# Attention of a ViT tower: scores and turned scores interleaved on four row groups, values as four products on four column groups

## The chip, the cores and the metric

The kernel runs on one core of a Trainium2 chip. The metric is the device time of one execution in microseconds: the median of 3 runs of the kernel before, all of them given. Every stage of the model runs in one launch, one after the other, and the change touches one of them.

## The reference, cut to what matters

The reference is a small vision model: a tokenizer, an attention over the image's tokens and 196 shared ones, a soft mixture of experts, a second mixing layer and a switch layer. Only the attention is touched. The queries that reach the output are those of the 257 own tokens of an image (256 patches and one class token), the keys are 257 + 196 = 453, there are 4 images and 12 heads of 16 channels:

```python
xt = jnp.concatenate([x, broadcast(sc_token)], axis=1)         # 257 + 196 rows
q, k, v = split((xt @ W_qkv).reshape(B, N1, 3, H, Dh))
attn = jax.nn.softmax(jnp.einsum('bhqd,bhkd->bhqk', q, k) * scale, axis=-1)
out = jnp.einsum('bhqk,bhkd->bhqd', attn, v)[:, :N]
return out @ W_proj + b_proj                                     # h = h + this
```

All of it is in fp32.

## The kernel before

The attention stage (`stage_attn`) is written engine by engine: each engine's instructions stand in the order of the code, and semaphores join them. It works through 12 chunks n; a chunk is one image b = n // 3 and four of its heads (c = n % 3). Each head has its 16 channels in its own 32 partitions (`QUAD`) of the query tile `qt` and the key tile `kt`, so a product over one head uses 32 of TensorE's 128 rows, a row group. PSUM (`ps`) has eight banks.

The softmax needs the maximum of each query's scores. So each chunk is computed twice:

- `scores(n, i)` (L650, matmul L657), four times a chunk: for two heads q the scores of 128 queries by 453 keys, one head in bank 0 and one in bank 1, on row groups i % 2 * 2 + q. It waits for `maxed`, as the banks must have been read. On VectorE, `negmax` (L856, L862) takes the negated maximum of both banks in one reduction (128 x 906 elements to 128 x 2).
- `max_rows(n)` (L661, L668) turns the maxima of the chunk into rows with the help of the identity (bank 7), and VectorE's `less_max` (L865, L867) adds them to the queries: `qa`, where a spare channel of each head now holds the negated maximum.
- `scores_t(n, i)` (L672, L683), four times a chunk: the turned scores, keys by 256 queries less the maximum, for two heads and two tiles u of keys, four products, in banks 2 and 3 or 4 and 5 by turns. The two heads (row groups i // 2 * 2 + q) are those of half a chunk, and i % 2 tells which two of the four tiles of keys (128, 128, 99 and 99 rows). ScalarE's Exp (L825) makes `pt` of them, one of four buffers.
- `values(n, i)` (L687, L701), four times a chunk: `pt` times the values, two tiles of keys u for two heads q. The output of a head is 32 partitions of bank 6, a column group of the array, so the four products lie on two column groups, two on each, one after the other. A spare channel of the values is one, so the sums of the softmax come with it.
- ScalarE copies bank 6 out (`oc`, L832); VectorE turns it, takes the reciprocal of the sums (L891, L893), GpSimd widens them (`widen`, L569), VectorE turns them back and multiplies (L908, L910): `ot`. GpSimd copies the column of the class token in and out (`cls_in`, `clso`).
- After the last chunk of an image, `project(b)` (L705, L710) multiplies by the output weights, VectorE adds it to `h` (L937) and normalizes the rows for the next stage (L917 to L931).

An fp32 product appears in the trace as two matmuls and two weight loads (two passes); the order of the program below shows it as one. The order around the change is that of the loop at L764: in a step (n, i), TensorE issues `scores(n + 1, i)`, `scores_t(n, i)`, then `values(n, i - 1)`; after four steps `max_rows(n + 1)` and `values(n, 3)`. Scores thus run four steps ahead of the turned ones. VectorE's loop (L884) has a maximum in each step, with the reciprocal after the first, the division after the third, and `less_max` at the end. Ahead of the loop (L729 to L762) the scores of chunk 0 stand between the last products of queries, keys and values, then come the class token's scores (L750: 12 products on four column groups), `max_rows(0)`, three filler matmuls (L84) and four transposes (L761).

Of the kernel before, what the change touches and what calls it, by code (L numbers as in the profile page):

```python
# [16 lines left out]
P = 128  # L17
B = 4
D = 192
DC = 2  # L20
DK = D // DC
NP_ = 256
# [4 lines left out]
QUAD = 32  # L27
# [479 lines left out]
def stage_attn(k, a):  # L507
    nc, ps = k.nc, k.ps
    with ExitStack() as st:
# [42 lines left out]
        with nc.Block() as block:  # L552
# [8 lines left out]
            def _(pool):  # L561
# [11 lines left out]

                for n in range(CHUNKS):
                    b, c = n // HC, n % HC
                    for i in range(4):
                        g, t = i // 2 * 2, i % 2 * 2
                        s, kr = 4 * n + i, P if i % 2 == 0 else 99
                        if s == 0:
                            pool.wait_ge(pct_r, 2)  # L580
                        if s >= 4:
                            pool.wait_ge(pv, s - 3)
# [4 lines left out]
                        if i == 0 and n >= 1:  # L587
                            widen(n - 1)
                    pool.wait_ge(oc_r, n + 1)
                    pool.tensor_copy(clso[:, b, c:c + 1], oc[:, n % 2, NP_:L]).then_inc(clso_r, 1)  # L590
                    if n >= HC and n % HC == 1:
                        done = slice(JT * (n // HC - 1), JT * (n // HC))
                        pool.wait_ge(next_squares, n // HC)
                        pool.tensor_tensor(k.rs[:, done], k.vd[:, done], k.half[:, done], ALU.pow
                                           ).then_inc(next_rstd, 1)
                widen(CHUNKS - 1)

            @block.tensor
            def _(pe):
# [50 lines left out]
                def scores(n, i):  # L650
                    b, c, j = n // HC, n % HC, i // 2
                    if 4 * n + i >= 1:
                        pe.wait_ge(maxed, 4 * n + i)
                    for q in range(2):
                        g = i % 2 * 2 + q
                        row = slice(QUAD * g, QUAD * (g + 1))
                        mm = pe.matmul(ps[:, q, 0:NK], qt[row, c, b, j * P:(j + 1) * P], kt[row, c, b, :],  # L657
                                       start=True, stop=True)
                    mm.then_inc(score, 1)

                def max_rows(n):  # L661
                    pe.wait_ge(maxed, 4 * n + 4)
                    if n >= 1:
                        pe.wait_ge(qa_r, n)
                    if n >= 4 and n % HC == 1:
# [6 lines left out]
                def scores_t(n, i):  # L672
                    b, c, s = n // HC, n % HC, 4 * n + i
# [4 lines left out]
                    for u in range(2):  # L678
                        at, kr = K_TILES[i % 2 * 2 + u]
                        for q in range(2):  # L680
                            g = i // 2 * 2 + q
                            row = slice(QUAD * g, QUAD * (g + 1))
                            mm = pe.matmul(ps[0:kr, 2 + s % 2 * 2 + q, u * NP_:(u + 1) * NP_],  # L683
                                           kt[row, c, b, at:at + kr], qa[row, n % 2, :], start=True, stop=True)
                    mm.then_inc(scored_t, 1)

                def values(n, i):  # L687
                    b, c, s = n // HC, n % HC, 4 * n + i
                    pe.wait_ge(exped, s + 1)
                    pe.wait_ge(cls_in, s + 1)  # L690
                    if i == 0 and n >= 1:
                        pe.wait_ge(oc_r, n)
                    if i == 0 and n == 0:
                        pe.wait_ge(pct_r, 2)
                    for u in range(2):
                        t = i % 2 * 2 + u
                        tile, vr = 3 * b + t if t < 3 else 3 * B, V_ROWS[t]
                        for q in range(2):
                            g = i // 2 * 2 + q
                            at = (4 * c + g) * VW  # L700
                            mm = pe.matmul(ps[QUAD * g:QUAD * (g + 1), 6, 0:L], vt[0:vr, tile, at:at + VW],  # L701
# [1867 lines left out]
```

## Time and profile before

| | us |
|---|---|
| median of 3 runs | 719.31 |
| lowest and highest run | 717.1, 723.74 |
| the profiled execution, its time | 713.31 |
| the profiled execution, its span | 711.5 |
| attention loop, from its first scores (112.64) to the end of the last copy out (253.18) | 140.54 |

The profiled execution is 6 us below the median of the three runs shown. Times in the trace are counted from the start of the span; about 1.8 us of the execution's time lie around the span. A row of the timeline gives the start, the duration from the first start to the last end, the engine, the line, the operation, and how many instructions were merged (xN); in brackets is how long the engine sat idle before, and what ended it. PE is TensorE's matmuls, PEld its weight loads. "32*128" is the part of the array that is used, rows by columns; "32x453" is what is streamed.

### The profile page before, as it was taken

What the parts mean: (1) busy time and instruction counts of PE and PEld (TensorE: products, weight loads), DVE (VectorE), ACT (ScalarE), POOL (GpSimd) and SP (SyncE); (2) the same over time, 40 slices, a digit from 0 to 9 for tenths busy, and PEclk for the clock granted to TensorE, in tenths of its full rate; (3) what the DMA queues carried; (4) which work ended last, traced back from release to release, by engine and by line L of the source; (5) the groups of instructions that cost most, each with busy time, mean ns of one, the idle gap of its engine ahead of it and who ended that gap; (6) DMA issues with size and microseconds to landing.
All of it is one profiled execution on the core that took longest, in us unless ns stands there. A gap on an engine that the chain in (4) does not pass through costs nothing. (4 is left out here: it accounts for less than half of the span.)

```text
span 711.5 us, 11049 instructions
## 1 busy us (share of the span) xinstructions
PE 634.8 (89%) x4382; PEld 449.5 (63%) x4382; DVE 280.3 (39%) x606; ACT 203.0 (29%) x481; POOL 143.0 (20%) x216
## 2 busy tenths in 40 slices
PE   2684999999999989888999999998988999989996
PEld 1452875454545543344899999988545556749995
DVE  0002444646465536995133333355362215302221
ACT  2222313434333414432633334400350001212220
POOL 6774000101010101442000000002006411232222
PEclk9685999999999999999999999999997999999999
DMA  7407700000000000501976777000722783166650
GB/s 208 158 6 276 225 1 1 1 0 2 1 1 1 1 1 0 170 11 41 359 311 266 275 296 291 5 1 1 272 81 56 243 328 170 41 216 192 186 180 1
DMA packets 27499, 86.75 MB, mean 122 GB/s; under 512 B 7822, under 2 KB 17351, under 8 KB 22330
## 3 DMA queue, kind: packets, MB, share of 16 engines
q1 hardware_dynamic: 24778, 82.89, 33.8%
q0 software_dynamic: 2672, 3.17, 1.6%
q8 instruction: 35, 0.57, 0.3%
q14 instruction: 14, 0.11, 0.1%
HBM read 79.68 MB, written 7.04 MB: 122 GB/s over the span
## 5 line engine op out<-in xcount | busy, mean ns | idle before, releaser
L1508 DVE TENSOR_TENSOR eo<-banks,b_rows 32x192 f32<-32x192 f32 x128 | 45.3, 354 | 91.3 <-PE banks L1458 71.0
L1489 ACT ACTIVATE hid<-banks,soft_b 128x128 f32<-128x128 f32 x192 | 51.2, 398 | 72.9 <-PE banks L1444 72.9
L862 DVE TENSOR_REDUCE nm<-banks 128x2 f32<-128x906 f32 x48 | 53.0, 1103 | 39.6 <-PE banks L657 39.6
L1458 PE MATMUL banks<-soft_pair_w,hid 128*128 128x192 f32 x384 | 66.4, 330 | 1.0 <-issue 1.0
L825 ACT ACTIVATE pt<-banks 128x1024 f32<-128x1024 f32 (+1 forms) x48 | 49.0, 1023 | 58.6 <-PE banks L683 58.6
L1458 PEld LDWEIGHTS banks<-soft_pair_w,hid 128*128 128x128 f32 x384 | 62.0, 190 | 2.9 <-issue 1.2
L657 PE MATMUL banks<-kt,qt 32*128 32x453 f32 x192 | 49.4, 590 | 6.2 <-DVE nm L862 3.8
L683 PE MATMUL banks<-qa,kt 32*128 32x256 f32 (+1 forms) x384 | 51.5, 386 | 0.0
L701 PE MATMUL banks<-pt,vt 128*32 128x257 f32 (+2 forms) x384 | 51.0, 386 | 0.4 <-ACT pt L825 0.3
L84 PE MATMUL banks<-dense 128*128 128x512 bf16 x168 | 45.6, 411 | 6.4 <-PEq L2489 5.8
L1439 PE MATMUL banks<-slots_a,soft_pair_w 128*128 128x128 f32 x384 | 45.9, 276 | 1.2 <-PEq L1154 1.1
L1439 PEld LDWEIGHTS banks<-slots_a,soft_pair_w 128*128 128x128 f32 x384 | 44.9, 192 | 2.4 <-issue 2.0
L683 PEld LDWEIGHTS banks<-qa,kt 32*128 32x128 f32 (+1 forms) x384 | 32.4, 172 | 13.0 <-issue 9.0
L1542 POOL TENSOR_TENSOR rs<-veps,half 128x1 f32<-128x1 f32 x9 | 4.9, 540 | 163.3 <-DVE veps L1522 163.3
L84 PEld LDWEIGHTS banks<-dense 128*128 128x128 bf16 x168 | 17.6, 108 | 26.0 <-issue 12.8
L701 PEld LDWEIGHTS banks<-pt,vt 128*32 128x32 f32 (+2 forms) x384 | 18.2, 109 | 24.4 <-issue 8.3
L1183 POOL TENSOR_TENSOR cw<-ex,f 128x1024 f32<-128x1024 f32 x9 | 23.1, 2572 | 42.5 <-ACT f L1285 42.5
L2392 PE MATMUL banks<-switch_wo,tile_ht 128*128 x180 | 31.7, 327 | 0.0
L657 PEld LDWEIGHTS banks<-kt,qt 32*128 32x128 f32 x192 | 14.4, 183 | 26.7 <-DVE nm L862 21.2
L2392 PEld LDWEIGHTS banks<-switch_wo,tile_ht 128*128 128x128 f32 x180 | 28.9, 190 | 0.1
L2437 DVE TENSOR_SCALAR tile_ht<-banks 128x384 f32<-128x384 f32 x15 | 8.4, 557 | 46.5 <-PE banks L2378 46.5
L1970 DVE TENSOR_TENSOR hy_prod<-banks,hy_x_spread 128x257 f32<-128x257 f32 x24 | 10.2, 426 | 41.0 <-PE banks L1877 41.0
(292 smaller groups left out, 1002.5 us busy)
## 6 DMA issues: line engine op xcount, KB each, us to landing
soft_pair_w<-in_spair SPq DMA_DIRECT2D x32, 1152.0 KB, 7.5
hy_band<-in_hband SPq DMA_DIRECT2D x6, 1540.0 KB, 6.6
route_tile_wi<-in_wi SPq DMA_DIRECT2D x15, 576.0 KB, 3.9
switch_wo<-in_wo SPq DMA_DIRECT2D x1, 4608.0 KB, 16.5
hy_x_spread<-x_rows SPq DMA_DIRECT2D x24, 128.5 KB, 5.2
sorted_x<-blank_rows SPq DMA_DIRECT2D x15, 193.0 KB, 6.7
route_tile_x<-sorted_x SPq DMA_DIRECT2D x15, 193.0 KB, 2.7
vt<-in_vt SPq DMA_DIRECT2D x1, 2496.0 KB
```

Source lines behind the costliest of these rows:

```text
L84: pe.matmul(k.ps[:, bank, :], k.dense[:, 0:P], k.dense[:, :], start=True, stop=True)
L657: mm = pe.matmul(ps[:, q, 0:NK], qt[row, c, b, j * P:(j + 1) * P], kt[row, c, b, :], start=True, stop=True)
L683: mm = pe.matmul(ps[0:kr, 2 + s % 2 * 2 + q, u * NP_:(u + 1) * NP_], kt[row, c, b, at:at + kr], qa[row, n % 2, :], start=True, stop=True)
L701: mm = pe.matmul(ps[QUAD * g:QUAD * (g + 1), 6, 0:L], vt[0:vr, tile, at:at + VW], pt[0:vr, s % 4, q, u, :], start=t == 0, stop=t == 3)
L825: act.activation(pt[0:kr, s % 4, :, :, 0:NP_], ps[0:kr, at:at + 2, :].rearrange("p g (t q) -> p g t q", t=2), ACT.Exp).then_inc(exped, 1)
L862: dve.tensor_reduce(nm[:, n % 2, j, at:at + QUAD + 1:QUAD], ps[:, 0:2, 0:NK], AXX, ALU.max, negate=True).then_inc(maxed, 1)
L1183: pool.tensor_tensor(cw[:, n % 2, :].rearrange("p (e s) -> p e s", e=EX), ex[:, n % EXR, :].rearrange("p (e s) -> p e s", e=EX), bc(f0[:, ...
L1439: pe.matmul(hidden(p, q, j), w[:, q * HID + j * P:q * HID + (j + 1) * P], slots_a[:, 2 * p + q, :], start=j % 4 == 0, stop=False)
L1458: mm = pe.matmul(ps[:, 6 + q, 0:D], hid[:, p % 2, q, j, :], w[:, at:at + D], start=j == 0, stop=j == HJ - 1)
L1489: ins = act.activation(hid[:, p % 2, q, j, :], hidden(p, q, j), ACT.Gelu, bias=k.b1[:, 2 * p + q, j:j + 1])
L1508: dve.tensor_tensor(eo[SL * r:SL * (r + 1), b, i, :], ps[SL * b:SL * (b + 1), 6 + e % 2, 0:D], b2[SL * r:SL * (r + 1), i, :], ALU.add).the ...
L2392: mm = pe.matmul(ps[:, 5 + r, 0:D], self.hst[:, r, j % 2, j // 2, :], k.wo[:, ds(e, 1), j, :].rearrange("p e n -> p (e n)"), start=j == 0, ...
```

## The change

It reorders the attention loop on all engines and cuts two of its operations differently:

- `scores(m, q)` is now one product of one head, with its own increment of `score` and its own wait for `maxed`. The step m = 4n + i counts through all chunks.
- `both_scores(n, i)` interleaves one step of each kind: scores of step s + 5 for head pair member 0, a turned product, scores for member 1, three turned products. The turned products now take two heads by i % 2 and tiles of keys by i // 2 (before: the other way round), so scores and turned scores of a step lie on four different row groups.
- `values(n, t)` takes one tile of keys t for all four heads: four products on four column groups. It needs the Exp of two steps, so it stands two steps behind.
- `max_rows(n + 1)` stands ahead of step (n, 3), not behind it; `project` moves to behind the first step of the next chunk but one, where its addition is no longer waited for by the `max_rows` that follows at once.
- VectorE's `negmax` is two reductions of 128 x 453 with a wait each; `less_max` moves ahead of the maximum of step (n, 3), the reciprocal to step 2, the division to step 3. GpSimd's and ScalarE's copies of a chunk's output move behind steps 2 and 1 of the next chunk.
- Ahead of the loop, the scores of step 4 are added behind `max_rows(0)`.

The numbers of products, columns and Exps are the same. The diff, cut to its core:

```diff
-                def scores(n, i):
-                    b, c, j = n // HC, n % HC, i // 2
-                    if 4 * n + i >= 1:
-                        pe.wait_ge(maxed, 4 * n + i)
-                    for q in range(2):
-                        g = i % 2 * 2 + q
-                        row = slice(QUAD * g, QUAD * (g + 1))
-                        mm = pe.matmul(ps[:, q, 0:NK], qt[row, c, b, j * P:(j + 1) * P], kt[row, c, b, :],
-                                       start=True, stop=True)
-                    mm.then_inc(score, 1)
+                def scores(m, q):
+                    n, i = m // 4, m % 4
+                    b, c, j, g = n // HC, n % HC, i // 2, i % 2 * 2 + q
+                    if m >= 1:
+                        pe.wait_ge(maxed, 2 * (m - 1) + q + 1)
+                    row = slice(QUAD * g, QUAD * (g + 1))
+                    pe.matmul(ps[:, q, 0:NK], qt[row, c, b, j * P:(j + 1) * P], kt[row, c, b, :],
+                              start=True, stop=True).then_inc(score, 1)
...
+                def both_scores(n, i):
+                    s = 4 * n + i
+                    ahead = s + 5
+                    if ahead < 4 * CHUNKS:
+                        scores(ahead, 0)
                     if i == 0:
                         pe.wait_ge(qa_r, n + 1)
                     if s >= 2:
                         pe.wait_ge(exped, s - 1)
+                    scores_t(n, i, 0, 0)
+                    if ahead < 4 * CHUNKS:
+                        scores(ahead, 1)
+                    scores_t(n, i, 0, 1)
+                    scores_t(n, i, 1, 0)
+                    scores_t(n, i, 1, 1).then_inc(scored_t, 1)
...
+                def values(n, t):
+                    b, c = n // HC, n % HC
+                    s = 4 * n + t // 2 * 2
+                    pe.wait_ge(exped, s + 2)
+                    pe.wait_ge(cls_in, s + 2)
...
+                    for g in range(HG4):
+                        at = (4 * c + g) * VW
+                        mm = pe.matmul(ps[QUAD * g:QUAD * (g + 1), 6, 0:L], vt[0:vr, tile, at:at + VW],
+                                       pt[0:vr, (s + g // 2) % 4, g % 2, t % 2, :], start=t == 0, stop=t == 3)
                     mm.then_inc(pv, 1)
...
+                for n in range(CHUNKS):
                     for i in range(4):
...
+                        if i == 3 and n + 1 < CHUNKS:
+                            max_rows(n + 1)
+                        both_scores(n, i)
+                        if i >= 2:
+                            values(n, i - 2)
+                        elif n >= 1:
+                            values(n - 1, i + 2)
+                        if i == 0 and n > HC and n % HC == 1:
+                            project(n // HC - 1)
...
-                    dve.tensor_reduce(nm[:, n % 2, j, at:at + QUAD + 1:QUAD], ps[:, 0:2, 0:NK], AXX, ALU.max,
-                                      negate=True).then_inc(maxed, 1)
+                    for q in range(2):
+                        dve.wait_ge(score, 2 * m + q + 1)
+                        at = QUAD * (2 * p + q) + DH
+                        dve.tensor_reduce(nm[:, n % 2, j, at:at + 1], ps[:, q, 0:NK], AXX, ALU.max,
+                                          negate=True).then_inc(maxed, 1)
```

TensorE in the loop, one chunk of the kernel before (kt,qt are scores, qa,kt turned scores, pt,vt values, ident,nm the maxima turned into rows), from the scores of step 0 on:

```order
L657 MATMUL banks<-kt,qt 128x453 x2
L683 MATMUL banks<-qa,kt 128x256 x4
L657 MATMUL banks<-kt,qt 128x453 x2
L683 MATMUL banks<-qa,kt 99x256 x4
L701 MATMUL banks<-pt,vt 32x257 x4
L657 MATMUL banks<-kt,qt 128x453 x2
L683 MATMUL banks<-qa,kt 128x256 x4
L701 MATMUL banks<-pt,vt 32x257 x4
L657 MATMUL banks<-kt,qt 128x453 x2
L683 MATMUL banks<-qa,kt 99x256 x4
L701 MATMUL banks<-pt,vt 32x257 x4
L668 MATMUL banks<-ident,nm 128x128 x2
```

and of the change, from step 2 of a chunk over step 3 into the next chunk:

```order
L660 MATMUL banks<-kt,qt 128x453
L678 MATMUL banks<-qa,kt 99x256
L660 MATMUL banks<-kt,qt 128x453
L678 MATMUL banks<-qa,kt 99x256 x3
L709 MATMUL banks<-pt,vt 32x257 x4
L670 MATMUL banks<-ident,nm 128x128 x2
L660 MATMUL banks<-kt,qt 128x453
L678 MATMUL banks<-qa,kt 99x256
L660 MATMUL banks<-kt,qt 128x453
L678 MATMUL banks<-qa,kt 99x256 x3
L709 MATMUL banks<-pt,vt 32x257 x4
```

Each step's two scores now stand among its four turned products, there is one group of values in every step, and the maxima are turned between steps 2 and 3.

VectorE in the loop, a chunk of the kernel before with nothing of the projection in it:

```order
L862 TENSOR_REDUCE nm<-banks 128x2
L867 TENSOR_TENSOR qa<-qt,banks 128x256
L862 TENSOR_REDUCE nm<-banks 128x2
L891 STREAM_TRANSPOSE oct<-oc 128x256
L893 RECIPROCAL rinv<-oct 128x8
L862 TENSOR_REDUCE nm<-banks 128x2 x2
L908 STREAM_TRANSPOSE rinvt<-rwide 128x256
L910 TENSOR_TENSOR ot<-oc,rinvt 128x256
L862 TENSOR_REDUCE nm<-banks 128x2
```

and of the change, such a chunk from the division of the one before it on:

```order
L911 STREAM_TRANSPOSE rinvt<-rwide 128x256
L913 TENSOR_TENSOR ot<-oc,rinvt 128x256
L879 TENSOR_REDUCE nm<-banks 128x1 x6
L905 STREAM_TRANSPOSE oct<-oc 128x256
L907 RECIPROCAL rinv<-oct 128x8
L884 TENSOR_TENSOR qa<-qt,banks 128x256
L879 TENSOR_REDUCE nm<-banks 128x1 x2
```

Eight small reductions stand for four large ones, and the division and the reciprocal now stand behind the maxima of steps 3 and 2. Ahead of the loop, TensorE before:

```order
L668 MATMUL banks<-ident,nm 128x128 x2
L84 MATMUL banks<-dense 128x512 x3
L761 MATMUL banks<-ident,pcr 128x128 x2
L761 MATMUL banks<-ident,pcr 99x128 x2
L657 MATMUL banks<-kt,qt 128x453 x2
```

and in the change:

```order
L670 MATMUL banks<-ident,nm 128x128 x2
L660 MATMUL banks<-kt,qt 128x453 x2
L84 MATMUL banks<-dense 128x512 x3
L775 MATMUL banks<-ident,pcr 128x128 x2
L775 MATMUL banks<-ident,pcr 99x128 x2
```

One pair of scores has moved from the loop to ahead of the filler.

## Rows read from the trace of the kernel before

**Rows 1.** The page: busy tenths and granted clock in 40 slices of the span.

```profile
PE   2684999999999989888999999998988999989996
...
PEclk9685999999999999999999999999997999999999
```

**Rows 2.** Windows: us, busy time of the five engines, PEclk, DMA share, GB/s.

```profile
112.64:253.18 140.54, 131.75 (x1028) 69.61 (x1028) 74.72 (x126) 54.29 (x62) 14.54 (x73) 1.00 0.00 1
...
18.00:36.00 18.00, 11.23 (x46) 7.51 (x43) 0.00 (x0) 3.61 (x8) 13.43 (x16) 0.66 0.48 152
36.00:54.00 18.00, 13.98 (x64) 9.38 (x63) 1.40 (x5) 4.64 (x9) 13.73 (x15) 0.87 0.08 6
54.00:72.00 18.00, 8.86 (x29) 5.04 (x30) 4.96 (x21) 4.09 (x12) 7.11 (x10) 0.53 0.74 294
```

**Rows 3.** Waits in the loop: us in total, times, longest.

```profile
PEld banks L657 <- DVE nm L862: 21.2, 33, 0.7
```

**Rows 4.** Timeline of one chunk: start us, us, engine, line, operation.

```profile
160.19 1.03 PE L657 MATMUL banks<-kt,qt 32*128 32x453 f32 x4
...
161.06 1.03 PE L683 MATMUL banks<-qa,kt 32*128 32x256 f32 x8
...
161.27 1.10 DVE L862 TENSOR_REDUCE nm<-banks 128x2 f32<-128x906 f32 x1 [1.54 <-PE banks L657]
...
162.29 0.43 DVE L891 STREAM_TRANSPOSE oct<-oc 128x256 f32<-128x256 f32 x1
...
162.43 0.65 PE L657 MATMUL banks<-kt,qt 32*128 32x453 f32 x2 [0.34 <-DVE nm L862]
...
162.44 0.68 PE L683 MATMUL banks<-qa,kt 32*99 32x256 f32 x4
...
162.91 0.54 PE L657 MATMUL banks<-kt,qt 32*128 32x453 f32 x2
...
163.48 1.06 PE L701 MATMUL banks<-pt,vt 128*32 128x257 f32 x8
...
166.76 0.43 DVE L908 STREAM_TRANSPOSE rinvt<-rwide 128x256 f32<-128x256 f32 x1
...
167.23 0.43 DVE L910 TENSOR_TENSOR ot<-oc,rinvt 128x256 f32<-128x256 f32 x1
...
168.72 1.06 PE L701 MATMUL banks<-pt,vt 128*32 128x257 f32 x8
...
169.72 0.71 PE L668 MATMUL banks<-ident,nm 128*128 128x128 f32 x4
...
171.35 1.03 PE L657 MATMUL banks<-kt,qt 32*128 32x453 f32 x4
```

**Rows 5.** Timeline around a projection.

```profile
192.03 2.22 PE L710 MATMUL banks<-wp,ot 128*128 128x192 f32 x12
...
194.98 0.68 PE L668 MATMUL banks<-ident,nm 128*128 128x128 f32 x4 [0.74 <-DVE h L937]
```

**Rows 6.** The same projection's addition, on VectorE.

```profile
194.28 0.55 DVE L937 TENSOR_TENSOR h<-h,banks 128x384 f32<-128x384 f32 x1 [2.89 <-PE banks L710]
```

**Rows 7.** Timeline ahead of the loop: class token's scores, its maximum, filler, transposes.

```profile
108.14 2.49 PE L750 MATMUL banks<-kt,qc 128*32 128x453 f32 x24
...
110.69 0.63 DVE L882 TENSOR_REDUCE nmc<-banks 128x1 f32<-128x453 f32 x1 [2.09 <-PE banks L750]
...
111.11 0.81 PE L84 MATMUL banks<-dense 128*128 128x512 bf16 x3
...
112.05 0.66 PE L761 MATMUL banks<-ident,pcr 128*128 128x128 f32 x4
```

**Rows 8.** Timeline of the loop's end.

```profile
249.45 1.11 PE L683 MATMUL banks<-qa,kt 32*99 32x256 f32 x8
...
252.79 0.39 ACT L832 ACTIVATE oc<-banks 128x257 f32<-128x257 f32 x1 [1.16 <-PE banks L701]
```

**Rows 9.** Values, one pass of a product: min/median/max ns.

```profile
L701 PE MATMUL banks<-pt,vt x384: 377/381/405, 115.9 to 252.4; 128*32 128x257 f32 x96, 98*32 98x257 f32 x48, 99*32 99x257 f32 x48
```

More of the change, by code:

```diff
@@ L677, in scores_t @@
                         pe.wait_ge(exped, s - 1)
[L678 to L684, printed above, removed]
@@ L728, in _ @@
                 pe.wait_ge(k_r, HC * LAST)
-                scores(0, 0)
+                for q in range(2):
+                    scores(0, q)
                 q_product(LAST, 0, 2)
                 q_product(LAST, 1, 3)
-                scores(0, 1)
+                for q in range(2):
+                    scores(1, q)
                 q_product(LAST, 2, 4)
                 k_product(LAST, 0, 5)
-                scores(0, 2)
+                for q in range(2):
+                    scores(2, q)
                 pe.wait_ge(q_r, HC * LAST + 2)
@@ L738, in _ @@
                 k_product(LAST, 2, 3)
-                scores(0, 3)
+                for q in range(2):
+                    scores(3, q)
                 pe.wait_ge(q_r, HC * B)
@@ L754, in _ @@
                 max_rows(0)
+                for q in range(2):
+                    scores(4, q)
                 pe.wait_ge(v_r, B)
@@ new lines, in add_projection @@
+                def add_projection(b):
+                    dve.wait_ge(proj, b + 1)
+                    hh = k.h[:, b * JT:(b + 1) * JT, :]
+                    dve.tensor_tensor(hh, hh, ps[:, 7, 0:JT * D].rearrange("p (j d) -> p j d", j=JT),
+                                      ALU.add).then_inc(h_r, 1)
+                for n in range(CHUNKS):
+                    for i in range(4):
+                        if i == 3 and n + 1 < CHUNKS:
+                            less_max(n + 1)
+                        if 4 * n + i + 5 < 4 * CHUNKS:
+                            negmax(4 * n + i + 5)
+                        if i == 2 and n >= 1:
+                            invert_sums(n - 1)
+                        if i == 3 and n >= 1:
+                            divide(n - 1)
+                        if i == 1 and n > HC and n % HC == 1:
+                            add_projection(n // HC - 1)
+                        if i == 2 and n > HC and n % HC == 1:
@@ L926, in _ @@
                                                      ALU.mult, ALU.max).then_inc(next_squares, 1)
[L927 removed]
+                        if i == 1 and n > HC and n % HC == 2:
                             b = n // HC - 1
```

176 lines of the change are left out of this document (75 added, 101 removed).

## The prediction

> **What bounds the kernel now.** I read the slices of the page first: TensorE is busy in nine tenths or more of nearly every slice from 72 us on, at the full clock [rows 1], and the attention loop is 140.54 us of the span with TensorE busy for 131.75 of them [rows 2]. So TensorE's sequence is the loop's length, and the list of waits names the only engine that it waits for often: VectorE's maximum, 21.2 us over 33 waits of the weight loads [rows 3]. The timeline of one chunk shows how both add up [rows 4]. A chunk runs from 160.19 to 171.35, 11.16 us, in three kinds of step:
>
> - Step 0: scores and turned scores lie on the same two row groups, so they go one after the other (160.19, 161.06). The maximum starts when the scores are out (161.27), lasts 1.10, and TensorE goes on at 162.43, 2.24 after the step's start.
> - Steps 1 and 2: the two kinds lie on four row groups and run side by side, 162.43 to 163.48, where the values start; then the values. Again the maximum releases the next scores.
> - Step 3: one after the other again, then values (168.72), maxima turned (169.72), values.
>
> Every third chunk has a projection of twelve matmuls, after which TensorE idles 0.74 until VectorE has added it to `h` and `max_rows` may run: 192.03 to 194.98 is 2.95 us [rows 5, 6].
>
> **The prices.** All are start-to-start distances in the rows, so they hold weight loads and the draining between kinds of tiling.
>
> - R, scores and turned products of a step on four row groups, and the change of tiling: 163.48 - 162.43 = 1.05 [rows 4]. Now every step is of this kind. By passes it is a load, then four passes of the turned products.
> - V, one group of values. Now two products on each of two column groups take 169.72 - 168.72 = 1.00 for four passes [rows 4]. A pass starts (1.06 - 0.38) / 3 = 0.22 after the one before it [rows 4, 9]. On four column groups only two are left: 1.00 - 0.44 = 0.56. That four column groups really run at once is shown by the class token's scores: 24 matmuls of 453 columns in 2.49 us [rows 7], where two rounds of two take 1.03 [rows 4]; six rounds of four at (2.49 - 1.03) / 4 = 0.37 fit, twelve rounds of two don't.
> - M, the maxima turned: from 169.72 to 171.35 lie M and one V, so M is 1.63 - 1.00 = 0.63, rounded up to 0.64 [rows 4]; its row is 0.71 long, so about 0.07 of a row is a tail that the next kind doesn't wait for.
> - S, from the start of scores to the start of their maximum: 161.27 - 160.19 = 1.08. D, a maximum over one bank of 453: 0.63 [rows 7]. One that follows another at once starts 0.55 after it, since the transpose at 162.29 starts 0.08 before the maximum ahead of it ends [rows 4]. From its end to TensorE: 162.43 - 162.37 = 0.06.
>
> **The change part by part.** Were TensorE never held, a step would be R + V = 1.61 and a chunk 4 x 1.61 + 0.64 = 7.1. But each bank has its own circle: scores 1.08, maximum 0.63, back 0.06: 1.77. Both are read by one VectorE, so the second comes 0.55 later when both were written together: 2.32. And the wait of the second scores has three turned products queued behind it, which end the step. Let a be the start of the first scores of a step, b of the second. Then the next a is the later of b + 1.61 (TensorE) and a + 1.77; the next b is the later of b + 1.77 and a + 2.32, and not before a. From the end of `max_rows`, a = b = 0:
>
> - next step: a 1.77, b 2.32.
> - next: VectorE divides in between: its transpose and product, 0.43 each [rows 4] with 0.05 between them, start at 2.18 and keep it until 3.01, where the scores were ready at 1.77 + 1.08 = 2.85. So a 3.93, b 3.01 + 0.55 + 0.63 + 0.06 = 4.25.
> - next: a 5.86, b 6.25.
> - now `max_rows` waits for the second maximum: 5.86 + 2.32 = 8.18; TensorE would have been ready at 6.25 + 1.61 = 7.86. With M it ends at 8.82.
>
> So a chunk is 8.82 instead of 11.16. The reciprocal and `less_max` hide under R on VectorE, which is busy for 74.72 / 12 = 6.2 us a chunk now [rows 2] and for four times 0.63 + 0.55 - 1.10 = 0.08 more then, well below 8.8. ScalarE needs 54.29 / 12 = 4.5 a chunk. The values find their Exps done: they stand a step later than before, behind M or R. GpSimd's copies are short and run ahead.
>
> The projection then takes its twelve matmuls alone, 2.22 less the tail of 0.07 = 2.15 [rows 5], with no wait behind it: `max_rows` comes two steps later. Before 2.95, now 2.15. The addition, 0.55 on VectorE [rows 6], stands where the pause has let VectorE catch up. The statistics were there before. If both delayed a maximum, it would cost some 0.5 three times; kept for the range.
>
> The end of the loop: from the last turned products at 249.45 (row 1.11 long, to 250.56) to the end of the copy (252.79 + 0.39 = 253.18) is 2.62 [rows 8]; it stays, as the last two groups of values are four passes as before. The last chunk has no scores: 3 x 1.61 + 1.11 + 2.62 = 8.56. Before, the same stretch was 140.54 - 8 x 11.16 - 3 x (11.16 + 2.95) = 8.93.
>
> Ahead of the loop, a pair of scores (161.06 - 160.19 = 0.87, and 0.10 for a change of tiling) goes between `max_rows` and the filler. The filler ends at 111.92 and TensorE waits there until 112.05 [rows 7], so at most 0.13 is hidden: +0.9.
>
> The sum: after, 8 x 8.82 + 3 x (8.82 + 2.15) + 8.56 = 112.0; before 140.5; 28.5 less, and 0.9 more ahead: **27.6 us less**. The profiled execution of 713.3 would be 685.7. The median of the runs shown is 6 above it, so I put the change at 719.3 - 27.6 = **691.7**. The stages behind start when this one ends and need nothing from it sooner; DMA is idle in the loop (0.00) [rows 2].
>
> Two prices can be off on both sides. A change of tiling costs about 0.10 now (what R holds beyond a load of 0.09 and four passes of 0.22); there will be nine a chunk instead of eight. At 0.15 each it would cost 0.05 x 9 x 12 = 5 us. D is one row; were it 0.55 the circle gains 0.16 a step at best (7 us), were it 0.70 it loses 0.14 (7 us).
>
> **A rule against it.** At 162.43 and 162.44 first passes of scores and of turned products start together, and the turned products' second passes are in the row that begins at 162.44, while the scores' second passes, earlier in the program, start at 162.91 [rows 4]. So passes on other row groups overtake. The Trainium skill, "TensorE: Matmul & The Clock Gate", Part 3, says the opposite: matmuls start and end in program order. By that rule the interleaved step could not run at R; the trace does not agree, and by the row the step is 1.05.
>
> **The rivals.**
>
> - *Passes start in program order after all.* For the new order with its waits no row exists. A first pass of scores takes 162.91 - 162.43 = 0.48 with its load, so the second 0.87 - 0.48 = 0.39 [rows 4]. If none starts before the one ahead of it in the program, the starts of the step's twelve passes add up to 0.48 + 0.22 + 0.39 + 4 x 0.22 = 1.97, step 1.97 + 0.10 + 0.56 = 2.6, chunk 4 x 2.6 + 0.64 = 11.0. Left of the gain: 0.12 x 8 + 0.9 x 3 - 0.9 = 3: 716. Against it: the row above. Chance 0.05.
> - *Restarts cost more than 0.06.* After a projection, 194.28 + 0.55 = 194.83 releases TensorE only at 194.98 [rows 5, 6]: 0.15, since that wait stands in an instruction of its own. If the 48 steps lose 0.1 to 0.25 each so: 5 to 12 us, time 697 to 704. For it: twice as many waits; against it: the waits for a maximum cost 0.06 now. Chance 0.16.
> - *Values don't run four wide* with streams of 128 rows each: V stays 1.00, the step 2.05 when unheld and about 2.2 with the circles, +0.8 a chunk: 701. Against it: the class token's scores [rows 7]. Chance 0.04.
> - *The circles don't bind*, as the stagger settles at the bank's own 1.77: 4 x 1.77 + 0.64 + 0.4 = 8.1 a chunk, 8 us better: 683. Chance 0.07.
> - *Slower: the clock.* TensorE now waits inside every step. Where it was busy for 62, 78 and 49 in 100, the granted clock fell to 0.66, 0.87 and 0.53 of full on the mean, that is, to 1.2 GHz for a part [rows 2]. At 1.2 GHz passes double: R about 1.95, V 1.0, chunk about 13.1: 4.3 x 12 = 52 lost on a gain of 27.6. It decides once over half of the loop runs so; in the whole loop, 743. Against it: the idle pieces are at most 0.4 us, shorter than the 0.74 behind each projection, at a clock of 1.00 [rows 2, 5]. Chance 0.03.
>
> The forecast keeps 0.65. The range leaves out the order rule, the clock and a little at each end: 684 to 703. About 1% is what a measurement of this kernel can tell from no change. Faster by over 1% (below 712): 0.92; within 1%: 0.05; slower: 0.03.
>
> **What would show it.** In the profile after: starts of `max_rows` 8.8 apart, 11.0 where a projection lies between; turned products, first start to values, 1.05 to 1.6 a step, the excess being the wait of the second scores for a maximum; values' rows 0.6 long; 96 maxima of 0.63; no TensorE idle on `h`; a clock of 1.00; a loop near 112 us. Wrong: steps of 2.6 with no wait named (order), or waits for maxima that end over 0.1 before TensorE starts (restarts).

## The result, and the profile after

The change is faster: 689.59 us (median of 10 runs, 686.99 to 700.6) against 717.56 (10 runs, 715.64 to 723.74), 28.0 us less. The ratio of the two is 0.9596, with a 95% interval of 0.9562 to 0.9631. The forecast was 27.6 less. The 700.6 is a run in the slow state, which the ratio leaves out; the other nine lie between 686.99 and 695.2.

The profiled execution of the change took 689.42 us, with a span of 687.6. That is 23.9 below the profiled execution of before, not 28, and the difference lies outside the attention. The stages behind the loop took 458.31 us in the profile of before and 462.23 in that of after, with the same instructions. In the ten kernels of the experiments, which leave these stages alone, they took between 461.1 and 466.4. One of them, e6, is built from the kernel before and took 463.4. So the profiled execution of before, 713.31, was a favourable one behind the loop, which fits its place 6 us below the median. Compared here is therefore the attention itself, from the start of `max_rows(0)` to the end of the last copy out: 253.18 - 110.56 = 142.62 before, 225.41 - 110.96 = 114.45 after, **28.2 less**.

Windows of after, columns as in [rows 2], for the loop and for all that follows; the first answers to the first row there:

```profile
113.75:225.41 111.66, 106.98 (x1024) 60.14 (x1024) 74.64 (x169) 53.23 (x62) 16.34 (x73) 1.00 0.01 1
225.41:687.64 462.23, 427.10 (x2982) 326.00 (x2980) 181.30 (x423) 122.88 (x363) 82.33 (x83) 0.98 0.44 154
```

The loop is 111.66 us long (140.54 before). TensorE is busy for 106.98 of it, 96 in 100, at a clock of 1.00.

The waits in the loop, which answer to [rows 3]:

```profile
PEld banks L660 <- DVE nm L879: 19.3, 51, 0.9
PEld banks L670 <- DVE nm L879: 7.2, 11, 0.7
```

The maximum now releases weight loads of scores 51 times instead of 33, and 11 times those of `max_rows`, which it did not hold before. The two rows add up to 26.5 us where [rows 3] have 21.2, in a loop that is 28.9 us shorter: TensorE's matmuls are busy for 106.98 of the 111.66 us, so most of that time lies under matmuls still running, and these rows tell how often the maximum comes last, not what it costs. The page's group of the maxima, with a mean of 623 ns for one:

```profile
L879 DVE TENSOR_REDUCE nm<-banks 128x1 f32<-128x453 f32 x96 | 55.9, 623 | 31.6 <-PE banks L660 31.3
```

The view of their line, with the least, the middle and the longest of them in ns:

```profile
L879 DVE TENSOR_REDUCE nm<-banks x96: 618/622/631, 97.9 to 213.8; 128x1 f32<-128x453 f32 x96
```

One plain chunk, from `max_rows` to `max_rows`, TensorE and VectorE, as [rows 4]:

```profile
137.18 0.71 PE L670 MATMUL banks<-ident,nm 128*128 128x128 f32 x4 [0.21 <-DVE nm L879]
...
137.82 0.64 PE L660 MATMUL banks<-kt,qt 32*128 32x453 f32 x1
...
138.87 0.64 PE L709 MATMUL banks<-pt,vt 128*32 128x257 f32 x8
...
138.95 1.17 DVE L879 TENSOR_REDUCE nm<-banks 128x1 f32<-128x453 f32 x2 [0.60 <-PE banks L660]
...
139.63 0.64 PE L660 MATMUL banks<-kt,qt 32*128 32x453 f32 x1
...
140.03 0.43 DVE L911 STREAM_TRANSPOSE rinvt<-rwide 128x256 f32<-128x256 f32 x1
...
140.12 0.69 PE L660 MATMUL banks<-kt,qt 32*128 32x453 f32 x2
...
140.50 0.43 DVE L913 TENSOR_TENSOR ot<-oc,rinvt 128x256 f32<-128x256 f32 x1
...
140.84 1.16 DVE L879 TENSOR_REDUCE nm<-banks 128x1 f32<-128x453 f32 x2
...
141.24 0.64 PE L709 MATMUL banks<-pt,vt 98*32 98x257 f32 x8
...
141.81 0.64 PE L660 MATMUL banks<-kt,qt 32*128 32x453 f32 x1
...
142.06 0.64 PE L660 MATMUL banks<-kt,qt 32*128 32x453 f32 x1
...
143.69 0.64 PE L660 MATMUL banks<-kt,qt 32*128 32x453 f32 x1
...
144.16 0.64 PE L660 MATMUL banks<-kt,qt 32*128 32x453 f32 x1
...
144.82 1.17 DVE L879 TENSOR_REDUCE nm<-banks 128x1 f32<-128x453 f32 x2 [0.72 <-PE banks L660]
...
146.04 0.71 PE L670 MATMUL banks<-ident,nm 128*128 128x128 f32 x4 [0.21 <-DVE nm L879]
```

The reader is to see the stagger. At 137.82 both scores start together, since `max_rows` has waited for both maxima. From then on the first scores of a step start at 139.63, 141.81 and 143.69, and the second ones behind them, each held by its own maximum: at 142.06 and 144.16, and in the step at 139.63 inside the row of 140.12 (it holds a second pass of the first scores and, about 0.05 later, the first pass of the second ones). The two maxima of a step are one row of 1.17, two of 0.62 with 0.55 between their starts. The chunk is 146.04 - 137.18 = 8.86.

A projection, as [rows 5]:

```profile
150.67 2.22 PE L718 MATMUL banks<-wp,ot 128*128 128x192 f32 x12
152.82 0.64 PE L660 MATMUL banks<-kt,qt 32*128 32x453 f32 x1
```

TensorE goes straight on: 2.15 for it, and no row in the loop has TensorE waiting for the addition to `h`.

### The profile page after: what moved, and what is told of

Read it like the earlier page. It is cut to its first block and busy times, and to the rows that moved or that the text cites. A ratio compares the mean times of both kernels' runs of the same rounds, so it can differ in the third digit from the quotient of the medians.

```text
span 687.6 us, 11097 instructions
## 1 busy us (share of the span) xinstructions
PE 615.7 (90%) x4382; PEld 443.5 (64%) x4382; DVE 281.6 (41%) x654; ACT 201.9 (29%) x481; POOL 144.8 (21%) x216
## 5 line engine op out<-in xcount | busy, mean ns | idle before, releaser
L879 DVE TENSOR_REDUCE nm<-banks 128x1 f32<-128x453 f32 x96 | 55.9, 623 | 31.6 <-PE banks L660 31.3
L678 PE MATMUL banks<-qa,kt 32*99 32x256 f32 (+1 forms) x384 | 65.9, 399 | 0.0
L660 PE MATMUL banks<-kt,qt 32*128 32x453 f32 x192 | 62.5, 590 | 2.3 <-DVE nm L879 0.9
L84 PE MATMUL banks<-dense 128*128 128x512 bf16 x168 | 44.2, 402 | 6.4 <-PEq L2515 5.8
L678 PEld LDWEIGHTS banks<-qa,kt 32*99 32x99 f32 (+1 forms) x384 | 38.3, 172 | 4.2 <-issue 1.2
L660 PEld LDWEIGHTS banks<-kt,qt 32*128 32x128 f32 x192 | 22.5, 183 | 22.7 <-DVE nm L879 19.3
L588 POOL COPY pt<-pct 128x4 f32<-128x4 f32 (+1 forms) x48 | 8.4, 195 | 107.4 <-PE banks L709 63.8
L709 PE MATMUL banks<-pt,vt 128*32 128x257 f32 (+2 forms) x384 | 30.6, 392 | 0.6 <-ACT pt L843 0.6
L2418 PEld LDWEIGHTS banks<-switch_wo,tile_ht 128*128 128x128 f32 x180 | 28.9, 190 | 0.1
```

Source lines behind the costliest of these rows:

```text
L84: pe.matmul(k.ps[:, bank, :], k.dense[:, 0:P], k.dense[:, :], start=True, stop=True)
L678: return pe.matmul(ps[0:kr, 2 + s % 2 * 2 + q, u * NP_:(u + 1) * NP_], kt[row, c, b, at:at + kr], qa[row, n % 2, :], start=True, stop=True)
L879: dve.tensor_reduce(nm[:, n % 2, j, at:at + 1], ps[:, q, 0:NK], AXX, ALU.max, negate=True).then_inc(maxed, 1)
L2418: mm = pe.matmul(ps[:, 5 + r, 0:D], self.hst[:, r, j % 2, j // 2, :], k.wo[:, ds(e, 1), j, :].rearrange("p e n -> p (e n)"), start=j == 0, ...
```

## The experiments

All were built from the change, but for e6, which is built from the kernel before. "Attention" is the stretch defined above; a plain chunk is the distance of two `max_rows` with no projection between. Ratios are to the kernel before, with their intervals. It was run again beside each group of experiments, with medians of 718.09 (e1 to e4), 717.92 (e5 to e8) and 715.07 (e9, e10), so whole times of different groups are compared by their ratios. Each kernel has one profiled execution. Parts that an edit leaves alone agree in these: from `max_rows(0)` to the first scores of the loop it is 2.79 us in the change, e1, e2, e3, e5, e8 and e9, while the stages behind the attention differ by 5 us. So small effects are read from the stretch.

| | attention, us | plain chunk | whole, median | ratio |
|---|---|---|---|---|
| before | 142.6 | 11.13 to 11.16 | 717.56 | |
| the change | 114.5 | 8.86 | 689.59 | 0.9596 [0.9562, 0.9631] |
| e1 two row groups | 129.0 | 10.24 | 703.08 | 0.9789 [0.9713, 0.9864] |
| e2 not interleaved | 115.0 | 8.89 | 691.4 | 0.9630 [0.9561, 0.9699] |
| e3 values two wide | 122.8 | 9.47 | 696.97 | 0.9693 [0.9630, 0.9757] |
| e4 one maximum | 128.2 | 10.08 | 703.93 | 0.9765 [0.9696, 0.9833] |
| e5 short maximum | 100.7 | 7.55 | 676.27 | 0.9403 [0.9355, 0.9450] |
| e6 before, four row groups | 135.6 | 10.57 | 710.37 | 0.9878 [0.9830, 0.9927] |
| e7 one maximum, score first | 123.6 | 9.80 | 700.9 | 0.9770 [0.9711, 0.9830] |
| e8 score wait first | 112.9 | 8.72 | 687.07 | 0.9561 [0.9508, 0.9613] |
| e9 turned products ahead | 111.8 | 8.61 | 687.67 | 0.9597 [0.9559, 0.9635] |
| e10 and no filler | 111.4 | 8.61 | 686.63 | 0.9599 [0.9562, 0.9636] |

**e1: is it the four row groups?**

```diff
                 def scores(m, q):
-                    b, c, j, g = n // HC, n % HC, i // 2, i % 2 * 2 + q
+                    b, c, j, g = n // HC, n % HC, i // 2, (1 - i % 2) * 2 + q
...
                 def negmax(m):
-                    n, j, p = m // 4, m % 4 // 2, m % 2
+                    n, j, p = m // 4, m % 4 // 2, 1 - m % 2
```

> The scores of a step take the other pair of heads, so scores and turned scores of a step lie on the same two row groups again; order, waits and values stay those of the change. Theory (the gain comes from running both kinds side by side on four row groups): the row part of a step is again 0.87 + 0.96 = 1.83 instead of 1.05, a step 1.83 + 0.56 = 2.39, which hides the circle of the maxima (2.32); a chunk 4 x 2.39 + 0.64 = 10.2, the loop about 15 us longer than with the change (13 to 18). Rival (the gain comes from the order: scores five steps ahead, max_rows earlier, the projection's wait gone): within 3 us of the change.

Measured: 14.5 longer. TensorE's timeline over one step shows the two kinds one after the other again, scores, turned scores, values and the next scores:

```profile
143.88 1.04 PE L660 MATMUL banks<-kt,qt 32*128 32x453 f32 x4
144.74 1.03 PE L678 MATMUL banks<-qa,kt 32*128 32x256 f32 x8
145.71 0.64 PE L709 MATMUL banks<-pt,vt 98*32 98x257 f32 x8
146.28 1.04 PE L660 MATMUL banks<-kt,qt 32*128 32x453 f32 x4
```

0.86 + 0.97 + 0.57 = 2.40 a step, with no wait for a maximum left between them, and 4 x 2.40 + 0.64 for `max_rows` is the chunk of 10.24. So four row groups are worth 14.5 us in this kernel, and the rival, that the order alone makes the gain, is out. But e1 is still 13.6 us faster than the kernel before: about half of the 28.2 us stays when the four row groups are taken away. What is left in e1 are the values on four column groups, the two small maxima, the earlier `max_rows` and the later projection. The next experiments price the first two beside four row groups; the new order alone was not run.

**e2: is it the interleaving?**

```diff
                     if ahead < 4 * CHUNKS:
                         scores(ahead, 0)
+                        scores(ahead, 1)
...
                     scores_t(n, i, 0, 0)
-                    if ahead < 4 * CHUNKS:
-                        scores(ahead, 1)
                     scores_t(n, i, 0, 1)
```

> Both scores of a step stand ahead of all four turned products, everything else as in the change. Theory (passes on other row groups overtake, and the step ends 1.61 after the start of the second scores in either order): the loop within 1 us of the change, chunks 8.8 to 8.9. Rival 1 (interleaving itself is what lets four row groups run, since matmuls start in program order): the row part grows from 1.05 towards 1.8, the loop 10 us or more longer. Rival 2 (the first turned product ahead of the second scores hides part of the wait): 2 to 5 us longer.

Measured: 0.6 longer, 8.89 a chunk. TensorE's timeline of the first step of a chunk:

```profile
137.09 0.65 PE L660 MATMUL banks<-kt,qt 32*128 32x453 f32 x2
137.10 0.68 PE L678 MATMUL banks<-qa,kt 32*99 32x256 f32 x4
137.57 0.55 PE L660 MATMUL banks<-kt,qt 32*128 32x453 f32 x2
137.61 0.60 PE L678 MATMUL banks<-qa,kt 32*99 32x256 f32 x4
138.14 0.64 PE L708 MATMUL banks<-pt,vt 128*32 128x257 f32 x8
```

The program has both scores ahead of all turned products, yet the first of these start 0.01 behind the first passes of the scores, and the step is 138.14 - 137.09 = 1.05 long, as in the change. The row at 137.10 holds four passes of turned products in 0.68 us, so their second passes start before 137.57, where the second passes of the scores do. The Trainium skill, "TensorE: Matmul & The Clock Gate", Part 3, has matmuls start and end in program order. The first passes here do start in that order; the second passes of the scores are overtaken by passes of later products, so from pass to pass this trace does not agree. The rival, which had put passes in program order, is out. Interleaving itself is worth 0.6 us.

**e3: values on four column groups.** The four products of a step are two tiles of keys for two heads again; the waits of `values` stay.

```diff
-                    tile, vr = 3 * b + t if t < 3 else 3 * B, V_ROWS[t]
-                    for g in range(HG4):
+                    for u in range(2):
+                        w = t // 2 * 2 + u
+                        tile, vr = 3 * b + w if w < 3 else 3 * B, V_ROWS[w]
+                        for q in range(2):
+                            g = t % 2 * 2 + q
```

> The values of a step are two tiles of keys for two heads again, on two column groups, two products on each; the waits stay. Theory: V is 1.00 instead of 0.56; a step without waits 2.05, with the circles of the maxima about 2.2 on the mean; chunks 9.4 instead of 8.86, the loop 7 to 10 us longer, not the 12 x 4 x 0.44 = 21 us of the passes alone, since part of them lies in waits for a maximum. Rival (TensorE alone sets the pace): 19 to 21 us longer.

Measured: 8.4 longer. A group of values and the scores behind it, on TensorE:

```profile
140.47 1.06 PE L712 MATMUL banks<-pt,vt 128*32 128x257 f32 x8
141.46 0.64 PE L660 MATMUL banks<-kt,qt 32*128 32x453 f32 x1
```

V is 0.99 here and 141.81 - 141.24 = 0.57 in the change. 48 times 0.42 would be 20; more than half of it falls into what were waits for the maxima: the loads of scores wait for one 31 times here, 51 times in the change.

**e4 and e7: one maximum over both banks.**

```diff
-                        pe.wait_ge(maxed, 2 * (m - 1) + q + 1)
+                        pe.wait_ge(maxed, m)
...
-                    for q in range(2):
-                        dve.wait_ge(score, 2 * m + q + 1)
-                        at = QUAD * (2 * p + q) + DH
-                        dve.tensor_reduce(nm[:, n % 2, j, at:at + 1], ps[:, q, 0:NK], AXX, ALU.max,
-                                          negate=True).then_inc(maxed, 1)
+                    dve.wait_ge(score, 2 * m + 2)
+                    at = QUAD * 2 * p + DH
+                    dve.tensor_reduce(nm[:, n % 2, j, at:at + QUAD + 1:QUAD], ps[:, 0:2, 0:NK], AXX, ALU.max,
+                                      negate=True).then_inc(maxed, 1)
```

> One maximum over both banks (128 x 906, 1.10 us) with one wait, as before the change; scores of both heads wait for it. Theory (the circle of the maxima is the bound): the circle is 1.08 + 1.10 + 0.06 = 2.24 for every step, chunk 4 x 2.24 + 0.64 = 9.6 instead of 8.86, the loop 8 to 10 us longer. Rival (splitting only adds fixed cost to VectorE): the same or up to 3 us shorter.

Measured: 13.8 longer, chunks of 10.08. The direction is the theory's, the size is not. Two things were in it. The first shows in VectorE's and TensorE's timeline:

```profile
139.09 0.64 PE L660 MATMUL banks<-kt,qt 32*128 32x453 f32 x1 [0.63 <-DVE nm L878]
...
140.28 1.10 DVE L878 TENSOR_REDUCE nm<-banks 128x2 f32<-128x906 f32 x1 [1.24 <-PE banks L660]
...
141.44 0.71 PE L670 MATMUL banks<-ident,nm 128*128 128x128 f32 x4 [0.65 <-DVE nm L878]
```

The maximum starts 1.19 after its scores and not 1.08. The code waits for the turned maxima (`mrow`) first and for the scores second; before the change the scores came first. So e7 is e4 with the two waits exchanged:

```diff
-                    if n >= 2:
-                        dve.wait_ge(mrow, n - 1)
                     dve.wait_ge(score, 2 * m + 2)
+                    if n >= 2:
+                        dve.wait_ge(mrow, n - 1)
```

> As the kernel with one maximum over both banks, but VectorE's wait for the scores is written ahead of its wait for the turned maxima, as it was before the change. There the maximum began 1.19 after its scores, not 1.08, with a wait of its own, an instruction of 0.02, that ended 0.065 ahead of it. Theory (a second wait becomes an instruction of its own, and the one that comes last should be the one on the reduction): the maximum begins 1.08 to 1.13 after its scores, the circle is 2.24 to 2.29, chunks 9.6 to 9.8 instead of 10.08, the loop 3 to 5 us shorter than with the waits the other way round and 8 to 10 longer than with the change. Rival (the extra 0.11 is that of two increments by scores that end together): chunks stay at 10.0 to 10.1.

The same three places in its timeline, scores, maximum and `max_rows`:

```profile
137.16 0.64 PE L660 MATMUL banks<-kt,qt 32*128 32x453 f32 x1
...
138.27 1.10 DVE L878 TENSOR_REDUCE nm<-banks 128x2 f32<-128x906 f32 x1 [1.17 <-PE banks L660]
...
139.43 0.71 PE L670 MATMUL banks<-ident,nm 128*128 128x128 f32 x4 [0.59 <-DVE nm L878]
```

Measured: 138.27 - 137.16 = 1.11 from scores to maximum, chunks of 9.80, the attention 4.7 shorter than in e4 and 9.1 longer than in the change. The change has its two waits the other way round; e8 below has them as e7 does, and to it the difference is 123.6 - 112.9 = 10.7. That is what the split of the maximum is worth. The second thing in e4 is the clock, in windows of its chunks (that from 151.52 holds a projection, the others none; the last two are the places of the second and third, one image later):

```profile
151.52:163.09 11.57, 9.63 (x97) 5.93 (x97) 6.62 (x11) 4.37 (x5) 1.23 (x6) 1.00 0.00 1
163.09:174.78 11.69, 10.21 (x85) 4.97 (x85) 7.59 (x18) 4.48 (x5) 2.00 (x7) 0.74 0.01 1
174.78:185.19 10.41, 7.90 (x84) 4.35 (x84) 6.16 (x10) 4.38 (x5) 1.23 (x6) 0.96 0.00 0
131.36:141.44 10.08, 7.56 (x85) 4.01 (x85) 6.16 (x10) 4.37 (x5) 1.23 (x6) 1.00 0.01 2
196.76:206.89 10.13, 7.56 (x85) 4.01 (x85) 7.60 (x18) 4.37 (x5) 1.94 (x7) 1.00 0.01 2
206.89:217.32 10.43, 7.56 (x84) 4.01 (x84) 6.16 (x10) 4.37 (x5) 1.23 (x6) 1.00 0.00 1
```

In the chunk from 163.09 on the granted clock was 0.74 on the mean, that is, at 1.2 GHz for half of it, and 0.96 in the chunk behind it. These two chunks took 11.69 and 10.41. The same two places one image later, at a clock of 1.00, took 10.13 and 10.43. So the lower clock cost about 1.5 us, and the other 3.1 or so of the 4.7 between e4 and e7 go with the order of the waits. (Why a chunk takes 10.43 and not 10.08 at full clock stays open.) TensorE had been busy for 83 in 100 of the chunk ahead of the fall, and for 75 in 100 of a plain one. The kernel of e7, busy for 96.03 of 120.77 (80 in 100), kept a clock of 1.00. Why it fell in the one and not in the other was not tried.

**e5: does the circle of the maxima bind?** The maxima are over the 196 shared keys alone.

```diff
-                        dve.tensor_reduce(nm[:, n % 2, j, at:at + 1], ps[:, q, 0:NK], AXX, ALU.max,
+                        dve.tensor_reduce(nm[:, n % 2, j, at:at + 1], ps[:, q, L:NK], AXX, ALU.max,
```

> The maxima are taken over the 196 shared keys alone (leaves out the 257 own keys; a softmax does not change with the number that is subtracted as long as nothing overflows). All waits and orders stay. A maximum gets 0.27 shorter (257 elements less). Theory (the circle scores, maximum, back is the bound of every step): a circle of 1.13 + 0.36 + 0.06 = 1.55 is below the step of 1.61 that TensorE needs, so TensorE alone sets the pace: chunks 7.1 to 7.5 instead of 8.86, the loop 14 to 17 us shorter. Rival (TensorE's own sequence or Exp is the bound, the waits for maxima only show where the time would pass anyway): less than 5 us shorter.

Measured: 13.8 shorter, chunks of 7.55. The loop's window:

```profile
113.60:211.46 97.86, 96.74 (x1023) 56.31 (x1024) 52.38 (x168) 53.22 (x62) 16.54 (x73) 1.00 0.01 1
```

Scores, values and next scores of a step whose two scores start together, in TensorE's timeline:

```profile
137.60 0.64 PE L660 MATMUL banks<-kt,qt 32*128 32x453 f32 x1
138.67 0.64 PE L709 MATMUL banks<-pt,vt 99*32 99x257 f32 x8
139.24 0.64 PE L660 MATMUL banks<-kt,qt 32*128 32x453 f32 x1
```

TensorE is busy for 96.74 of 97.86 us, 99 in 100; a step that nothing holds is 139.24 - 137.60 = 1.64, where R + V had been put at 1.61. The edge of the expectation, 14, was missed by 0.2: 4 x 1.64 + 0.64 = 7.2 would be a chunk without any wait, and 0.35 of waits is left. The two circles are still staggered: in two of a chunk's four steps the second scores start 0.19 and 0.17 after the first.

**e6: one part alone, on the kernel before.** Heads and tiles of the turned scores exchanged, and the other pair of heads for the scores, so that all steps run on four row groups.

```diff
                 def scores(n, i):
-                        g = i % 2 * 2 + q
+                        g = (1 - i % 2) * 2 + q
...
                 def scores_t(n, i):
-                        at, kr = K_TILES[i % 2 * 2 + u]
+                        at, kr = K_TILES[i // 2 * 2 + u]
-                            g = i // 2 * 2 + q
+                            g = i % 2 * 2 + q
```

The same exchange stands in `values`, in ScalarE's Exp, in `negmax` and in GpSimd's copies.

> The kernel before with one part of the change alone: the turned products take heads by i % 2 and tiles of keys by i // 2, the scores of a step the other pair of heads, so every step runs on four row groups; order, values, one maximum a step and all waits as before. Theory: the steps 0 to 2 stay at the circle of a maximum over both banks (2.24 each), only step 3 gets shorter, by 1.83 - 1.05 = 0.8, of which 0.1 to 0.2 is lost to a new wait; chunks 10.4 to 10.6 instead of 11.16, the loop 7 to 9 us shorter than before. Rival (four row groups are worth 14.5 us here too, as when they are taken out of the change): 14 us or more shorter.

Measured: 7.0 shorter than before, chunks of 10.57, half of what e1 lost. TensorE's first steps of a chunk:

```profile
161.08 0.65 PE L657 MATMUL banks<-kt,qt 32*128 32x453 f32 x2 [1.09 <-DVE nm L862]
162.16 1.06 PE L701 MATMUL banks<-pt,vt 128*32 128x257 f32 x8
163.31 0.65 PE L657 MATMUL banks<-kt,qt 32*128 32x453 f32 x2
```

The part is worth 14.5 in one kernel and 7.0 in the other, because here the one large maximum holds the steps at 163.31 - 161.08 = 2.23, whatever the row groups do. The parts need each other.

**e8 to e10: what the findings give.** e8 is the change with the waits of `negmax` exchanged as in e7.

> The change with VectorE's wait for the scores ahead of its wait for the turned maxima. Theory: the first maximum of a step starts 1.08 instead of 1.13 after its scores; where it is the one that holds the next step, 0.05 less a step: chunks 8.75 to 8.82 instead of 8.86, the loop 1 to 2.5 us shorter. Rival (the place of the wait costs nothing): the loop within 0.3 us.

Measured: 1.6 shorter (112.90 against 114.45), chunks of 8.72, a little below the expectation. The first scores of a chunk and their maxima:

```profile
137.91 0.64 PE L660 MATMUL banks<-kt,qt 32*128 32x453 f32 x1
...
138.97 1.17 DVE L879 TENSOR_REDUCE nm<-banks 128x1 f32<-128x453 f32 x2 [0.53 <-PE banks L660]
```

From scores to maximum it is 138.97 - 137.91 = 1.06, and 138.95 - 137.82 = 1.13 in the change. The traces show where the 0.07 comes from: in the change the wait for the scores is an instruction of its own, 0.02 long, at 138.89, and the reduction starts 0.065 behind its start; in e8 it is the wait for the turned maxima that stands by itself, at 138.04, and the wait for the scores is on the reduction. e9 adds the turned products ahead of the second scores:

```diff
                     scores_t(n, i, 0, 0)
-                    if ahead < 4 * CHUNKS:
-                        scores(ahead, 1)
                     scores_t(n, i, 0, 1)
                     scores_t(n, i, 1, 0)
                     scores_t(n, i, 1, 1).then_inc(scored_t, 1)
+                    if ahead < 4 * CHUNKS:
+                        scores(ahead, 1)
```

> VectorE's wait for the scores first, and in each step all four turned products ahead of the second scores. Theory: what follows the second scores in a step is then their own two passes (0.87 and a change of tiling, 0.97) instead of four turned passes (1.07), 0.10 less from b to the next a; the circles take part of it: chunks 8.60 to 8.68 instead of 8.72, the loop 0.5 to 1.5 us shorter than with the wait alone. Rival (the second scores' circle binds alone): no change.

Measured: another 1.1 shorter (111.80), chunks of 8.61. e10 leaves out `keep_busy(k, pe, 2, 3)` as well.

> As the one before, without the three filler matmuls ahead of the loop. Theory: they end about 0.7 after the class token's Exp, which they were to bridge, since the scores of step 4 now stand ahead of them: 0.5 to 0.7 us shorter between max_rows(0) and the loop, chunks unchanged, the clock stays at 1.00. Rival: TensorE waits for the Exp instead, no gain.

TensorE's timeline at the start of the loop, the scores ahead of it, the transposes of `pcr` and the first scores of the loop:

```profile
111.63 1.03 PE L660 MATMUL banks<-kt,qt 32*128 32x453 f32 x4
112.59 0.66 PE L774 MATMUL banks<-ident,pcr 128*128 128x128 f32 x4
113.37 0.64 PE L660 MATMUL banks<-kt,qt 32*128 32x453 f32 x1
```

Measured: 0.4 shorter in the stretch (111.39), a little less than expected, since the transposes start as soon as the scores end (112.59), but the first scores of the loop come 0.78 behind them, at 113.37. That is 1.74 after the scores of step 4 (111.63), so they now wait for the maximum of their bank. In sum e10's attention is 3.1 us shorter than the change's. The whole times cannot tell these three kernels from the change: their intervals cover each other. They beat the change in the stretch only.

## Why the prediction was right, point by point

- *R, four row groups at once, 1.05.* Right: 138.87 - 137.82 = 1.05 in the first step of a chunk; e1 takes it away and loses 14.5.
- *V, 0.56.* Measured 0.57; the spacing of the passes, (1.06 - 0.38) / 3, is 0.227 and was cut to 0.22, or V would have been put at 0.55. The rival's working gave 0.8 a chunk more for values two wide; e3 has 9.47 - 8.86 = 0.6, and 8.4 us in all.
- *The circles.* From the end of `max_rows` (137.82) the prediction put the starts of the first scores at 1.77, 3.93 and 5.86, of the second ones at 2.32, 4.25 and 6.25, and the next `max_rows` at 8.18. The rows give 1.81, 3.99 and 5.87; about 2.35, 4.24 and 6.34; and 8.22. The chunk came out at 8.86 for 8.82, closer than its terms were (next point). e4, e5 and e7 show by its size, in both directions, that the maximum is what holds the step.
- *The wait that VectorE's maxima got.* Mis-sized: S was taken as 1.08 from before, but the change writes the wait for the scores second, and the first maximum of a step starts 138.95 - 137.82 = 1.13 after its scores. e8 takes the extra wait away: the chunk is 8.72, 0.14 less. So with S as it was meant, the sum of 8.82 would have been 0.10 too high. In e8 the maximum starts 1.06 after its scores and not 1.08, and of the starts put at 1.77, 4.25 and 8.18 its timeline has the first at 139.66 - 137.91 = 1.75, the second at 142.08 - 137.91 = 4.17 and the third at 145.99 - 137.91 = 8.08; S, D and the way back to TensorE were each put 0.01 or 0.02 too high, and that adds up over four steps. Two errors of 0.14 and 0.10 went against each other, and that the chunk was hit to 0.04 is in part luck.
- *The projection.* A chunk with it is 10.94 for 10.97; the chunk behind it is 8.97 instead of 8.86, 0.11 lost each time, below the 0.5 each that was kept for the range.
- *Ahead of the loop.* Mis-sized: 0.9 more was expected, 0.7 came: the loop starts 2.08 after `max_rows(0)` before (112.64 - 110.56) and 2.79 after (113.75 - 110.96).
- *The sum.* A loop of 112.0 was expected, 111.66 was measured; attention as a whole 28.2 less for 27.6. The misses go both ways here too. The ten distances between `max_rows` in the loop (119.52 to 214.52) add up to 95.0 (7 x 8.82 + 3 x 10.97 = 94.65 by the prediction). The start of the loop to the first `max_rows`, and the last one to the last chunk's first turned products, are together 8.0, where a whole chunk of 8.82 was put: the first steps have no values yet, and no scores are left at the end. From there to the end of the copy it is 8.64 for 8.56.
- *The rivals.* Program order of passes: out by e2. Costlier restarts: out; TensorE starts 0.05 to 0.07 after a maximum ends (144.82 + 1.17 = 145.99 releases `max_rows` at 146.04). Values not four wide: out by e3's difference. Circles that don't bind: out; that would have given chunks of 8.1, and e5 shows a kernel in which they hardly do. The clock: it stayed at 1.00 in the loop of the change's profiled execution, and fell once in that of e4, so such a fall can happen in this loop.
- What the prediction did not have: the profiled execution of before took 3 to 8 us less behind the attention than all others. The median of before moved from 719.31 to 717.56 with more runs, so 691.7 was put 1.8 too high by its start and 0.4 by the difference, for a measured 689.59. The start is as large as many of the terms above.

## What to carry to other kernels

When an engine's step is held by a circle (write a bank, read it on another engine, write it again), write down when each wait is met for a few steps in a row; the pattern of two staggered circles gave a chunk of 8.82 (8.86 measured, 8.72 once the extra wait was gone), where TensorE's own sequence would have said 7.1. A part of a change has no price of its own: four row groups were worth 14.5 us with the split maxima and 7.0 without. And of several waits ahead of one instruction, write the one that is met last first.

## What the runs showed of the hardware

- Passes of fp32 products on different row groups don't all keep the program's order (e2): the second passes of turned products start before the second passes of the scores that stand ahead of them in the program, and a step on four row groups with two kinds of stream takes 1.05, against 0.86 + 0.97 = 1.83 on two (e1).
- Four column groups with four different moving tensors of 128 rows run side by side: four fp32 products of 257 columns take 0.57, and 0.99 on two column groups (the change and e3), the change of tiling included.
- The order in which two waits are written ahead of a VectorE instruction matters: 0.07 to 0.08 where the one written second is met last (from scores to maximum 1.19 in e4 and 1.11 in e7, 1.13 in the change and 1.06 in e8).
- The granted clock can fall to 1.2 GHz for a few microseconds inside a loop in which TensorE is busy for 75 to 83 in 100 (e4: 0.74 on the mean of one chunk); in e7 and the change, with 80 and 96 in 100 over the loop, it stayed at 1.00.
